# A four-layer residual stack on one core: state turned in halves, biases laid into PSUM by ScalarE, set-up moved ahead, and another way to the last batch's denominators

## The diff under test

In the GRU the sum `h` and its transpose are made in two halves of 64 columns, TensorE starts on the first half of the contraction, and the shuffle of the state moves between `a` and `d`. The biases, added up in the set-up, lie in SBUF as whole f32 tiles; ScalarE copies them into PSUM two pairs ahead, in the place of TensorE's small bf16 matmuls. The bias and state loads and the clearing of the state tiles are issued in the set-up and in L0. In L3 the last batch's denominators are spread over the partitions by one matmul per group with a 0/1 matrix and inverted there by VectorE, which also finishes those rows; its residual rows are loaded early in the last step.

```diff
+    act.dma_start(g.gru_bias[...], rows).then_inc(g.gru_bias_loaded, 16)      # l0_part, step 1: 16 of these
+    act.dma_start(g.gru_h_swap[...], group_of(g.cond, j)).then_inc(g.gru_h0_loaded, 16)      # and 4 of these
...
 # gru_part, GpSimd
-            pool.memset(bias[:, :, :], 0.0).then_inc(setup, 1)
-            pool.memset(h_swap[:, :], 0.0).then_inc(setup, 1)
-            pool.memset(hT[:, :, :, :], 0.0).then_inc(setup, 1)
-            pool.wait_ge(setup, 3)
-            pool.tensor_copy(hT[:, 0, :, HALF:QW], g.condT[:, :, :]).then_inc(hT0_ready, 1)
+            pool.tensor_copy(x_st[:, 0, :, :, :], first_chunk(g)[:, :, :, 0:2].rearrange("p k b t -> p k t b")).then_inc(x_ready, 1)
             pool.wait_ge(copied, 1)
-            stage(0, 0)
 # gru_part, TensorE: feed
-                    wait(pe, done, 2 * (pair - 1))
-                    for j in range(TC):
-                        pe.matmul(out[QW * j:QW * j + QW, 0:(slots.stop - slots.start) * P], ones[:, :],
-                                  bias[:, slots, :].rearrange("p g (c j f) -> p j g c f", c=TC, j=TC)[:, j],
+                    if isinstance(pair, int) and pair < 2:
+                        slots = (slice(0, 1), slice(1, 3), slice(3, 4))[gate]
+                        pe.matmul(out[:, 0:(slots.stop - slots.start) * P], g.ident[:, :], bias[:, slots, :].rearrange("p a n -> p (a n)"),
                                   start=True, stop=True, skip_group_check=True)
+                    else:
+                        wait(pe, biased, GATES * (pair - 2) + gate + 1)
 # recur
+                for half in range(2):
+                    wait(pe, hT_ready, 2 * t + half - 1)
+                    for which in gates[:2]:
+                        products(which, range(2 * half, 2 * half + 2))
+                products(gates[2], range(TC))
 # gru_part, ScalarE, after the second step of a pair
+            def prefill(par, steps):
+                wait(act, r_done, steps)
+                act.activation(r_ps[par][:, 0:P], bias[:, 0, :], ACT.Copy).then_inc(biased, 1)
+                act.activation(n_ps[par][:, 0:2 * P], bias[:, 1:3, :].rearrange("p a n -> p (a n)"), ACT.Copy).then_inc(biased, 1)
+                wait(act, z_done, steps)
+                act.activation(z_ps[par][:, 0:P], bias[:, 3, :], ACT.Copy).then_inc(biased, 1)
 # gru_part, VectorE, after a
+                    if not (isinstance(t, int) and t == 0):
+                        dve.stream_shuffle(h_swap[:, :], h_sb[:, :], SWAP).then_inc(swap_done, 1)
...
-                    dve.tensor_tensor(h_sb[:, :], n_sb[:, :], e_sb[:, :], ALU.add).then_inc(h_done, 1)
-                    wait(dve, added, t - 1)
-                    wait(dve, h_done, t + 1)
-                    dve.transpose(hT[:, 1 - p, :, (1 - p) * HALF:(1 - p) * HALF + QW],
-                                  h_sb[:, :].rearrange("p (c f) -> p c f", f=QW)).then_inc(hT_ready, 1)
-                    dve.stream_shuffle(h_swap[:, :], h_sb[:, :], SWAP).then_inc(swap_done, 1)
+                    for half in range(2):
+                        cols = slice(2 * QW * half, 2 * QW * half + 2 * QW)
+                        dve.tensor_tensor(h_sb[:, cols], n_sb[:, cols], e_sb[:, cols], ALU.add).then_inc(h_done, 1)
+                        if half == 0:
+                            wait(dve, added, t - 1)
+                        wait(dve, h_done, 2 * t + half + 1)
+                        dve.transpose(hT[:, 1 - p, 2 * half:2 * half + 2, (1 - p) * HALF:(1 - p) * HALF + QW],
+                                      h_sb[:, cols].rearrange("p (c f) -> p c f", f=QW)).then_inc(hT_ready, 1)
 # l3_part, last batch, per group of four heads, in slots 11, 19 and 27 of the last step and slot 1 of the one after
+                pe.matmul(task_ps[:, :], sel[:, :], o_sb[:, LAST % 2, grp, :], start=True, stop=True).then_inc(den_spread, 1)
...
+                dve.reciprocal(rden_last, task_ps[:, :]).then_inc(last_recip, 1)
+                dve.wait_ge(last_recip, grp + 1)
+                dve.tensor_tensor(o_sb[:, LAST % 2, grp, :], o_sb[:, LAST % 2, grp, :], rden_last, ALU.mult).then_inc(last_weighted, 1)
+                dve.wait_ge(last_weighted, grp + 1)
+                dve.wait_ge(last_x3[grp], 16 * GH)
+                dve.tensor_tensor(out_last[grp], out_last[grp], o_sb[:, LAST % 2, grp, :], ALU.add).then_inc(last_scaled, 1)
```

More of the change, by code:

```diff
@@ L162, in setup_part @@
         rows_sb = sb("rows_sb", [B, T], BF16)
-        bias_f = sb("bias_f", [2 * GATES, T], F32)
-        bias_b = sb("bias_b", [2 * GATES, 3, T], BF16)
+        bias_f = [sb("bias_i", [GATES, T], F32), sb("bias_h", [GATES, T], F32)]
+        bias_sum = sb("bias_sum", [GATES, T], F32)
         unit_sb = sb("unit_sb", [H3 // 2, T], F16)
@@ L181, in _ @@
             for n, bias in enumerate((g.l2_bi, g.l2_bh)):
-                sp.dma_start(bias_f[GATES * n:GATES * n + GATES, :], bias.rearrange("(k n) -> k n", k=GATES))\
-                  .then_inc(bias_loaded, 16)
+                sp.dma_start(bias_f[n][:, :], bias.rearrange("(k n) -> k n", k=GATES)).then_inc(bias_loaded, 16)
             sp.wait_ge(rows_ready, 1)
@@ L186, in _ @@
             sp.wait_ge(bias_ready, 1)
-            sp.dma_start(g.bias_dram, bias_b[:, :, :]).then_inc(bias_stored, 16)
+            for slot, (rows, gate) in enumerate(((bias_sum, 0), (bias_f[0], 2), (bias_f[1], 2), (bias_sum, 1))):
+                sp.dma_start(g.bias_dram[slot:slot + 1, :], rows[gate:gate + 1, :]).then_inc(bias_stored, 16)
             sp.wait_ge(unit_set, 1)
@@ L190, in _ @@
             sp.wait_ge(rows_stored, 16)
-            sp.wait_ge(bias_stored, 16)
+            sp.wait_ge(bias_stored, 64)
             sp.wait_ge(unit_stored, 16)
@@ L201, in _ @@
             pool.memset(unit_sb[:, :], UNIT).then_inc(unit_set, 1)
+            pool.memset(g.gru_h_swap[:, :], 0.0).then_inc(state_set, 1)
+            pool.memset(g.gru_hT[:, :, :, :], 0.0).then_inc(state_set, 1)
+            pool.wait_ge(state_set, 2)
+            pool.wait_ge(rows_ready, 1)
+            pool.tensor_copy(g.gru_hT[:, 0, :, B:QW], g.condT[:, :, :]).then_inc(state_set, 1)
         @block.tensor
@@ L434, in load_gru_weights @@
                     act.dma_start(w[:, k, slot, :], dram[k * P:k * P + P, gate * T:gate * T + T]).then_inc(g.gru_w_loaded, 16)
+                elif n < 2 * TC * GATES + TC:
+                    j = n - 2 * TC * GATES
+                    for slot in range(4):
+                        rows = bass.AP(tensor=g.bias_dram.tensor, offset=g.bias_dram.offset + slot * T + j * QW,
+                                       ap=[[0, QW], [P, TC], [1, QW]])
+                        act.dma_start(g.gru_bias[QW * j:QW * j + QW, slot, :].rearrange("p (c f) -> p c f", c=TC), rows)\
+                           .then_inc(g.gru_bias_loaded, 16)
+                else:
+                    j = n - 2 * TC * GATES - TC
+                    act.dma_start(g.gru_h_swap[QW * j:QW * j + B, :].rearrange("p (c f) -> p c f", c=TC), group_of(g.cond, j))\
+                       .then_inc(g.gru_h0_loaded, 16)
             def evac_sums(s, par, grp):
@@ L713, in gru_part @@
         wi, wh = gru_weights(g)
-        bias = sb("gru_bias", [P, 4, T], BF16)
-        ones = sb("gru_ones", [P, QW], BF16)
         x_st = sb("gru_x_st", [P, 2, TC, 2, B], F32)
-        hT = sb("gru_hT", [P, 2, TC, QW + HALF], F32)
-        h_swap = sb("gru_h_swap", [P, P], F32)
+        hT, h_swap, bias = g.gru_hT, g.gru_h_swap, g.gru_bias
         r_sb, z_sb, n_sb = sb("gru_r", [P, P], F32), sb("gru_z", [P, P], F32), sb("gru_n", [P, P], F32)
@@ L723, in gru_part @@
         a_ps = g.bank[7]
[L725 to L728, removed]
+        biased = sem("biased")
         x_ready, x_used = sem("x_ready"), sem("x_used")
@@ L742, in _ @@
         def _(sp):
-            sp.wait_ge(setup, 3)
-            for j in range(TC):
[L745 to L748, removed]
             for n, w in enumerate((g.l3_wq, g.l3_wk, g.l3_wv)):
@@ L838, in recur, with products @@
             def recur(t, p, par):
-                wait(pe, hT_ready, t)
                 rows = HALF if p == 0 else QW
                 state = slice(QW - rows, QW)
-                for out, cols, gate, done in ((r_ps[par], slice(0, P), 0, r_in), (n_ps[par], slice(P, 2 * P), 1, n_in),
-                                              (z_ps[par], slice(0, P), 2, z_in)):
-                    for k in range(TC):
+                gates = ((r_ps[par], slice(0, P), 0, r_in), (n_ps[par], slice(P, 2 * P), 1, n_in), (z_ps[par], slice(0, P), 2, z_in))
+                def products(which, ks):
+                    out, cols, gate, done = which
+                    for k in ks:
                         for j in range(TC):
@@ L849, in recur @@
                                              group_of(wh[:, k, gate, :], j), start=False, stop=True, skip_group_check=True)
-                    last.then_inc(done, 1)
+                    if TC - 1 in ks:
+                        last.then_inc(done, 1)
```

(91 more changed lines are left out.)

28 lines of the change are left out of this document (12 added, 16 removed).

## The computation

```python
x = x + L0(x, cond, Wq, Wo)
x = x + L1(x, cond[:, None, :])
x = x + L2(cond, x, W_ih, W_hh, b_ih, b_hh)
x = x + L3(x, cond, Wq, Wk, Wv, b)

# L2, one step; W_* are 512 x 1536, h is 16 x 512
gi = x_t @ W_ih + b_ih
gh = h @ W_hh + b_hh
r = sigmoid(i_r + h_r);  z = sigmoid(i_z + h_z)
n = tanh(i_n + r * h_n)
h = (1 - z) * n + z * h

# L3, per batch and head
y = softmax(mask(Q K^T / 4 + b)) @ V
```

## Where the time went without the edit

| | us |
|---|---|
| median of 3 executions | 2931.43 |
| lowest, highest | 2927.92, 2931.69 |
| the profiled execution | 2927.91 |
| its span | 2926.1 |
| TensorE busy in it (91%) | 2669.5 |
| VectorE busy (67%) | 1959.9 |
| ScalarE busy (43%) | 1243.8 |
| GpSimd busy (20%) | 593.9 |

### Its profile

How to read it: one execution, slowest core, us unless ns; L and a number is a source line. 1 busy time by engine, 2 the same in 40 slices (tenths; PEclk the granted TensorE clock), 3 DMA queues, 4 the chain that set the end, 5 groups by cost and what they waited for, 6 DMA issues and landing times. The chain is left out here.

```text
span 2926.1 us, 116431 instructions
## 1 busy us (share of the span) xinstructions
PE 2669.5 (91%) x48668; PEld 1507.1 (52%) x48668; DVE 1959.9 (67%) x3770; ACT 1243.8 (43%) x1939; POOL 593.9 (20%) x720
## 2 busy tenths in 40 slices
PE   6999999999769999999999999995999999999983
PEld 2233333333268898988888988892222222222220
DVE  4555555555668777777777777545777777777770
ACT  1444544444311111111111111111678787888874
POOL 0000000000011121212122212111234444344443
PEclk8999999999989999999999999997999999999997
DMA  1311101011100000000000000003434434445431
GB/s 43 111 31 48 52 26 51 28 50 38 35 14 0 0 0 1 0 1 0 0 0 0 0 0 0 0 1 81 89 94 111 119 98 111 109 104 125 101 82 48
DMA packets 120076, 131.98 MB, mean 45 GB/s; under 512 B 30500, under 2 KB 83662, under 8 KB 119930
## 3 DMA queue, kind: packets, MB, share of 16 engines
q1 hardware_dynamic: 116502, 124.35, 16.4%
q10 hardware_dynamic: 3456, 6.29, 0.8%
HBM read 86.15 MB, written 44.41 MB: 45 GB/s over the span
## 5 line engine op out<-in xcount | busy, mean ns | idle before, releaser
L848 PE MATMUL exp_ps<-region,gru_hT 128*16 128x128 f32 x16384 | 498.5, 274 | 55.3 <-DVE gru_hT L931 44.9
L1392 DVE TENSOR_REDUCE x<-exp_ps 128x2 f32<-128x1024 f32 x352 | 426.3, 1222 | 103.3 <-PE exp_ps L1498 101.6
L848 PEld LDWEIGHTS exp_ps<-region,gru_hT 128*16 128x16 f32 x16384 | 428.3, 103 | 123.4 <-DVE gru_hT L931 123.4
L1333 ACT ACTIVATE region<-exp_ps,x 128x1024 f32<-128x1024 f32 x336 | 370.0, 1110 | 77.4 <-PE exp_ps L1471 77.4
L548 DVE TENSOR_REDUCE l_maxes<-exp_ps 128x2 f32<-128x1024 f32 x176 | 215.3, 1225 | 223.4 <-PE exp_ps L614 220.9
L873 ACT ACTIVATE gru_r<-exp_ps 128x128 f32<-128x128 f32 x256 | 71.0, 277 | 623.2 <-PE exp_ps L848 623.2
L779 POOL TENSOR_TENSOR xT<-xT,gru_hT 128x64 f32 (+1 forms) x256 | 133.3, 521 | 913.1 <-DVE gru_hT L931 896.9
L900 DVE SCALAR_TENSOR_TENSOR xT<-x,condT,xT (+1 forms) x420 | 318.3, 801 | 0.0
L833 PE MATMUL exp_ps<-region,gru_x_st 128*32 128x128 f32 x8192 | 285.7, 274 | 0.0
L1484 PE MATMUL bank<-region,x 128*17 128x512 f32 x2048 | 271.2, 601 | 7.4 <-ACT region L1333 4.4
L848 PE MATMUL bank<-region,gru_hT 128*16 128x128 f32 (+1 forms) x8192 | 270.5, 273 | 0.0
(11 more groups left out here) (167 smaller groups left out, 3932.6 us busy)
## 6 DMA issues: line engine op xcount, KB each, us to landing
region<-key_query_scratch SPq DMA_DIRECT2D x128, 192.0 KB
key_query_scratch<-x SPq DMA_DIRECT2D x48, 256.0 KB, 2.4
key_query_scratch<-region SPq DMA_DIRECT2D x48, 256.0 KB, 2.5
l_xin<-in_x SPq DMA_DIRECT2D x16, 512.0 KB, 4.2
l_rden<-rden_scratch SPq DMA_DIRECT2D x128, 64.0 KB, 2.0
l_xres<-in_x SPq DMA_DIRECT2D x16, 512.0 KB, 3.6
x_scratch<-x SPq DMA_DIRECT2D x16, 512.0 KB, 2.8
l_rden<-rden_scratch SPq DMA_DIRECT2D x256, 32.0 KB, 1.8
```

The lines of the kernel that those rows point to most:

```text
L848: last = pe.matmul(out[QW * j:QW * j + rows, cols], hT[:, p, k, state], group_of(wh[:, k, gate, :], j), start=False, stop=True, skip_group ...
L1333: act.activation(probs[:, 2 * (seg % 2) + hp, :, :], pairs[ring.place[2 * slot]][:, :, :], ACT.Exp, scale=factors[:, 2:3])\
L1392: dve.tensor_reduce(maxes[:, half, qt, head % HH:head % HH + 2], pairs[ring.place[2 * slot + 1]][:, :, :], AX_X, ALU.max).then_inc(taken[" ...
```

## Expected

Three places act, each with its own bound; the recurrent stage is a chain of latencies, 4.40 us a step. Sum: 2931.4 - 27 (steps) - 6 (stage start, first layer) - 24 (end) = 2874 us, between 2856 and 2896.

## Measured

New time over old: 0.9834, so faster.

| | before | after |
|---|---|---|
| median of 4 executions, us | 2931.16 | 2880.80 |
| lowest, highest, us | 2927.92, 2931.69 | 2879.27, 2882.81 |
| span of the profiled execution, us | 2926.1 | 2881.0 |
| TensorE busy, us | 2669.5 | 2652.3 |
| VectorE busy, us | 1959.9 | 2040.6 |

The ratio is 0.9834, with a 95% interval from 0.9820 to 0.9848: 50.4 us by the medians, 45 to 53 us by the interval. Its marks are the first and the last `m` of the recurrent stage (VectorE's product of r with the state's part of n, once a step) and the last evacuation of weighted sums by ScalarE, its copy of them out of PSUM.

What follows compares the result with a forecast made beforehand.

Steps and rivals of the forecast that it cites:

- all three of its terms: Whole kernel: -27 us for the recurrent steps, -6 us for stage start and first layer, -24 us for the end.
- The end: After the last sums' evacuation: spreading matmul, reciprocal, multiplication, addition and stores end near 2902 us instead of 2926, -24 us.
- The step as a chain of latencies, not TensorE's work: Recurrent stage: latencies bound the 4.40 us step though TensorE looks full; its input products end 0.1 to 0.2 us early.
- The bias copies by ScalarE: Recurrent step: ScalarE's copies fit its idle time, and TensorE's slack grows by the removed bias matmuls.
- The step, forecast at 0.13 us over some 228 steps: Recurrent stage: half-wide sum and transpose each about 0.07 us shorter; about 0.13 us over some 228 steps, -30 us.
- The 28 steps in which VectorE also computes three taps of the convolution: Recurrent stage: VectorE is the bound in these steps, which lose about 0.1 us each, +3 us.
- The start of the recurrent stage: TensorE's wait from 826.4 to 834.6 us for clearing and bias loads becomes one copy of about 0.7 us: -7.5 us.
- 1 to 2 us lost in the first layer: First layer: 20 extra DMA issues on ScalarE and the bias copies may cost 1 to 2 us.
- The way to a slower kernel: Recurrent stage: r's sigmoid delays m by 0.4 us a step; 70 us net over 256 steps, about 2965 us; slower 0.03.

## Looking back

### Why the prediction was right, and which terms were mis-sized

The forecast was 2874 us (2856 to 2896), and 2880.8 us were measured. The main cause is two chains of latencies made shorter: the one behind the last batch (23.9 us of the 45.1 us between the two profiled executions) and the one of each recurrent step (19.7 us). The forecast added up to 57 us, 50.4 us came: all three of its terms turned out smaller.

- **The end, forecast -24 us.** The kernel before sent the last batch's denominators through DRAM twice; from the last evacuation to the end it took 35.4 us, afterwards 11.5 us, while the three earlier spreading matmuls lengthened the last batch by 2.3 us (1.5 us were allowed): 21.7 us net. With this part alone in the kernel before, it took 2909.7 us, 20.1 us less (16 to 25 us by the interval). The reciprocal, estimated at 3.3 us, took 3.36 us. Overlooked was the queue of DMA issues: the last four stores waited some 1.3 us for others ahead of them.
- **The step as a chain of latencies, not TensorE's work: right.** With the sum and the transpose in one piece again, and all else of the change left, a step took 4.40 us as before; with the halves alone it took 4.27 us, although TensorE still made the bias matmuls and had no slack left in every second step. The halves as built are worth 14.9 us of the 255 steps in the changed kernel, and 35.0 us once tanh carries its wait for a again. The bias copies by ScalarE, which were said to fit into idle time, do fit, and bring nothing to such a step.
- **The step, forecast at 0.13 us over some 228 steps, -27 us with 3 us taken off for steps with three taps: mis-sized; 19.7 us were measured.** The looped steps did become 0.13 us shorter, but not as the sum had it, and the match is luck. The sum and the transpose gave 0.07 us each, as estimated; a further 0.07 us came with a change of place: before, the transpose carried VectorE's wait for GpSimd, and its wait for h stood in an instruction ahead, with the transpose 0.07 us behind it (1504.63 and 1504.70 us); in the changed kernel a register op has the wait for GpSimd (1507.54 us, 0.16 us ahead of the transpose at 1507.70 us), and the transpose carries the wait for h itself, in the 192 looped steps; 0.08 us were lost at ScalarE's tanh, which started 0.41 us behind a, VectorE's sum that it reads, for 0.33 us: its wait for a, the one that ends last, had moved out into the register op ahead, and tanh started 0.08 us behind that (1506.39 and 1506.47 us). The forecast had neither, and they nearly cancel. In the 64 steps that VectorE runs outside its loop, the first and the last 32, the gain at the transpose was missing, and they became only 0.05 us shorter. With the count for tanh's other wait computed earlier, and nothing else changed, tanh started 0.33 us behind a, a step took 4.19 us and the kernel 2860.2 us: that is what the loss cost.
- **The 28 steps in which VectorE also computes three taps of the convolution, forecast +0.1 us each: right.** 4.56 became 4.67 us in three of the four in every 32 steps. With the halves alone they took 4.82 us; with the state whole and the rest of the change 4.39 to 4.41 us: the halves lengthen them by 0.26 us, and the rest of the change, the shuffle's move most likely, shortens them by 0.15 us.
- **The start of the recurrent stage, forecast -7.5 us, and 1 to 2 us lost in the first layer: mis-sized.** The wait itself went as forecast: TensorE's first bias matmul came 0.55 us after the first instruction of the stage for 8.24 us, 7.7 us sooner. But from that instruction to the first m (VectorE's product of r with the state's part of n) 14.6 us became 10.2 us, a gain of only 4.4 us. Two terms had been put at nothing: 2.0 us more between the first bias matmul and the first state products, where the bias matmuls with the f32 unit matrix took 0.5 to 1.2 us each, for 0.2 to 0.5 us, and the granted clock stood at 0.50 of full for the first 4 us, for 3 us before; and 1.25 us more from there to m, since ScalarE's table load (1.28 us), which had run while all waited, came to stand behind the wait for the first products. A loss in the first layer could not be told from the spread of several microseconds between executions.
- **The way to a slower kernel**, r's sigmoid or ScalarE's copies holding up m by 0.4 us: it did not come. m starts 2.02 us after the products before and 2.01 us after. What did come from that side was smaller and elsewhere, at tanh. The time given for this way, about 2965 us, does not follow from its own terms: 70 us on 2931.4 us, less 6 and 24 us, is about 2971 us.

Before the change, too, a wait stood in an instruction of its own ahead of tanh: that for the earlier step's h, 1.53 us ahead of tanh (1501.81 and 1503.34 us), and tanh came 0.33 us behind a. Where the wait that ends last is the one put ahead, the runs show a price of 0.06 to 0.08 us.

### What to carry to other kernels

In a chain of short dependent operations, split the last ones so that the consumer can start on the first half, and check that the consumer's own work covers the second half. Then look in the trace at which wait each instruction of the chain carries itself: it should be the one that ends last, and counts and register arithmetic belong ahead of it (at tanh that was 0.08 us a step and 20.1 us of the 255 steps). An edit that is to undo one part of a change must leave the counts as they were, or it measures the counts.

### What the runs showed of the hardware that was not expected

- An operation whose last-ending wait stands in an instruction ahead started 0.06 to 0.08 us later than with the wait in itself: tanh behind a at 0.39 and 0.41 us against 0.33 us, the sum behind e at 0.40 against 0.33 us, the half-wide transpose behind the sum at 0.33 against 0.26 us.
- With semaphore increments of two the waits of the two VectorE instructions that made them, the sum and the transpose, stood in instructions of their own, 0.07 us ahead (the sum in 256 steps); with increments of one the sum carried its wait itself and started 0.33 us behind e, for 0.40 us. With the wait at tanh, which the doubled counts had moved out too, the step took 4.55 us for 4.40 us.
- TensorE, shown as busy 90% or more of nearly every slice of the recurrent stage, was no bound: with the same state and input products it went along with 4.40, 4.27 and 4.19 us a step, and with the bias matmuls beside them with 4.40 and 4.27 us.
